# A post-norm block with ternary weights on eight cores: how the loads of w_up are issued, and how their last sums are made

## Chip, cores, metric

The kernel runs on the 8 cores of one Trainium2 chip. Each core works on its own 1024 of the 8192 rows and reads all weights; the cores exchange nothing. The metric is the device time of the slowest core in microseconds (us); every profile number is from one profiled execution.

## What is computed

Two steps on x = u of 8192 rows by 2048, each followed by a layer norm without gain or bias:

```python
x = layernorm(x + y1 + D_vec * x)          # y1 = x @ W_b_rank @ W_b_state, butterfly, @ W_c_rank @ W_c_model
up, gate = x @ wu.T, x @ wg.T               # 8192 x 2048 each
x = layernorm(x + (silu(up) * gate) @ wd.T)
# wu, wg, wd: ternary_quant(W): scale = mean(|W|) + 1e-8; q = clip(round(W / scale), -1, 1) * scale
```

The scale of a weight matrix is a mean over all of its 16.8 million entries, so nothing of it can be quantised before the whole matrix has been read once.

## The kernel before

The linear chain of the first step is folded into a matrix of rank 64. Each weight matrix is stored as 64 chunks of 128 x 2048 f32 (1 MB). The work of a core has these stages:

- **Sums of w_up, beside the first step.** SP issues the loads of all 64 chunks of w_up into eight buffers (slot0 to slot7, L226; the wait for a buffer's sum is `sum_waits`, L206 to L209), with the 8 tiles of u between them (L216). From the ninth load on, a load is issued when the sum of the chunk eight before is done, so eight loads are in flight. ScalarE (`w_sum`, L469, and L503 for half a chunk) and VectorE (DVE; L620, L660) sum absolute values of one chunk each into a column of acc_u. The order of chunks is such that the last ones loaded, chunks 0 to 7, stay in slot0 to slot7 and are quantised from there. The last chunk, number 7, comes in four quarters of 512 columns (L228), each with a semaphore of its own: ScalarE sums quarters 0 and 2 (L507), DVE quarters 1 and 3 (L664).
- **Total and thresholds of w_up.** TensorE waits for all sums and multiplies a matrix of ones by the 68 columns of acc_u (L394), DVE adds the 68 columns in PSUM to one (L678) and makes the thresholds (`threshold`, L667 to L675). Then DVE quantises chunk 0 in four pieces of 256, 256, 512 and 1024 columns (`quant`, L685 and L688), and chunk after chunk; chunks 8, 9, 10 and so on come through three buffers stq (L241). The loads of chunks 8, 9 and 10 stand on SP's queue right behind the four quarters.
- **Products with w_up.** TensorE takes 32 products of 512 columns for a chunk (L418), into one of four pairs of PSUM banks. For each chunk ScalarE applies silu into hid (L545); a chunk's bank is free when that is done. Between these activations ScalarE sums the chunks of w_gate (`chunk_sum`, L519) from four buffers which it loads itself (L511): two sums for each of the first seven chunks, then one, and none after chunks 16, 24, 32, 40 and 48. ScalarE issues the first two of these loads after its last sum of w_up; for the next two and before its first sum it waits until GpSimd has stored tiles 7 and 6 of z to HBM (z_scr, L289), which GpSimd issues after the thresholds.
- **Products with w_gate** (L418, DVE multiplies into hid, L726), with ScalarE summing w_down, and **products with w_down** (L427), layer norm and output.

Queue q1 of the profile holds SP's DMAs, q10 ScalarE's and q0 GpSimd's.

TensorE waits on its own sequence of semaphores ahead of the total (v_st, a_wst), and for the last copy of the transposed activations (a_sT).

Of the kernel before, what the change touches and what calls it, by code (L numbers as in the profile page):

```python
# [7 lines left out]
F32, BF16 = mybir.dt.float32, mybir.dt.bfloat16  # L8
AF = mybir.ActivationFunctionType
AXX = mybir.AxisListType.X  # L10
# [13 lines left out]
def build_core():  # L24
# [16 lines left out]
    EN = es.enter_context  # L41
# [31 lines left out]
    identb = EN(nc.sbuf_tensor("identb", [128, 128], BF16))  # L73
    ones = EN(nc.sbuf_tensor("ones", [128, 128], F32))
    hc = EN(nc.sbuf_tensor("hc", [128, 12], F32))
    acc_u = EN(nc.sbuf_tensor("acc_u", [128, 68], F32))
    acc_s = EN(nc.sbuf_tensor("acc_s", [128, 2 * EC], F32))
    accr = EN(nc.sbuf_tensor("accr", [128, 4], F32))
    bnst = EN(nc.sbuf_tensor("bnst", [128, TT * 24], F32))
# [124 lines left out]
    def sum_waits(e, i):  # L204

        if on_vector(i):  # L206
            e.wait_ge(v_st, vec.index(i) + 1)
        else:
            e.wait_ge(a_wst, sca.index(i) + 1)  # L209

    with nc.Block() as block:

        @block.sync
        def _(e):
# [3 lines left out]
            for i in range(EC):  # L218
                if i == 1:
                    load_u(0)  # L220
                if i % 6 == 0 and 0 < i < 6 * TT:
                    load_u(i // 6)
                if i >= 8:
                    sum_waits(e, i - 8)
                if i < EC - 1:
                    e.dma_start(out=slot[i % 8][:], in_=wu_in[sum_chunk(i)]).then_inc(d_w[i % 8], 16)  # L226
            for q in range(4):
# [5 lines left out]

            for n in stq_chunks:
                if n == RES:
                    e.wait_ge(t_y, 4 * TT)
                    e.wait_ge(t_sT, 2 * TT)
                    e.wait_ge(t_r, TT)
                if n >= RES + 3:
                    e.wait_ge(v_q, v_q_of(stq_chunks[stq_load(n) - 3]))  # L240
                e.dma_start(out=quant_src(n)[:], in_=chunk_src(n)).then_inc(d_q[stq_load(n) % 3], 16)  # L241

                if n == 133:
                    e.wait_ge(*mm_done(127))
                    load_z(0)
                if n == 140:
                    load_z(1)
                if n == 150:
                    e.wait_ge(a_st, 2 * EC)
                    load_z(2)  # L250
                if n == 181:
                    e.wait_ge(*mm_done(177))
                    load_z(3)
# [39 lines left out]
        def _(e):  # L293
# [95 lines left out]
                e.matmul(into[:, 0:1], ones[:], accr[:, m:m + 1], start=True, stop=True).then_inc(t_h, 1)  # L389


            e.wait_ge(v_st, len(vec) + 3)
            e.wait_ge(a_wst, len(sca) + 3)
            e.matmul(ps_r[:, 0:68], ones[:], acc_u[:, 0:68], start=True, stop=True).then_inc(t_h, 1)  # L394
            e.wait_ge(a_sT, 2 * TT)

            for n in range(2 * EC):

# [56 lines left out]
        def _(e):  # L455
# [49 lines left out]
            for q in (0, 2):  # L505
                e.wait_ge(d_l[q], 16)
                e.activation(out=junk[:, 1024 + 256 * q:1536 + 256 * q], in_=slot[7][:, 512 * q:512 * (q + 1)],  # L507
                             func=AF.Abs, accum_out=acc_u[:, 64 + q:65 + q]).then_inc(a_wst, 1)

            def load_sum(j):  # L510
                e.dma_start(out=gate_buf[sum_buf(j)][:], in_=sum_src(j)).then_inc(d_s[sum_buf(j)], 16)  # L511
# [61 lines left out]
        def _(e):  # L573
# [82 lines left out]
            for i in range(6 * TT, EC - 2, 2):  # L656
# [2 lines left out]
            e.wait_ge(d_w[6], 16 * 8)  # L659
            e.tensor_reduce(out=acc_u[:, 62:63], in_=slot[6][:, 0:1024], axis=AXX,  # L660
                            op=ALU.add, apply_absolute_value=True).then_inc(v_st, 1)
            for q in (1, 3):
                e.wait_ge(d_l[q], 16)
                e.tensor_reduce(out=acc_u[:, 64 + q:65 + q], in_=slot[7][:, 512 * q:512 * (q + 1)], axis=AXX,  # L664
                                op=ALU.add, apply_absolute_value=True).then_inc(v_st, 1)

            def threshold(m, total):  # L667
# [7 lines left out]
                e.wait_ge(v_h, 3 * m + 3)  # L675

            e.wait_ge(t_h, 1)
            e.tensor_reduce(out=accr[:, 0:1], in_=ps_r[:, 0:68], axis=AXX, op=ALU.add).then_inc(v_red, 1)  # L678
            e.wait_ge(v_red, 1)
            threshold(0, accr)  # L680

            def quant(n, lo=0, hi=CH):

# [136 lines left out]
```

## Time and profile before

| | us |
|---|---|
| median of 3 runs (1580.01 to 1580.92) | 1580.89 |
| the profiled execution | 1586.83 |
| its span on the slowest core, core 4, from first to last instruction | 1585.3 |
| TensorE busy in it | 1410.8 (89%) |
| VectorE busy | 947.0 (60%) |
| ScalarE busy | 484.3 (31%) |

The profiled execution took 1.5 us more than its span, and 5.9 us more than the median of the timed runs. TensorE is busy in 89% of the span and idle mostly in the stage of the sums of w_up. A busy share says nothing of which stage is bound by what; the rows below are read for that.

### The profile page before, as it was taken

How to read it: one execution, taken by the hardware profiler on the slowest of the kernel's cores; microseconds unless marked ns; L12 is line 12 of the kernel's file. 1: busy time of each engine (PE TensorE's matmuls, PEld its weight loads, DVE VectorE, ACT ScalarE, POOL GpSimd, SP SyncE). 2: the span in 40 equal slices, each digit the busy share in tenths (PEclk: the TensorE clock that was granted, in tenths of full speed). 3: DMA queues.
4: the chain of work that ended last, by engine and by line, in shares of the span. 5: the costliest groups of instructions: out<-in, count | busy, mean ns of one | idle time of the engine just before them, and what ended most of it. 6: DMA issues, size and time to landing. Idle time of an engine off the chain costs nothing.

```text
span 1585.3 us, 17181 instructions; the slowest of 8 cores (1582.6 to 1585.3 us)
## 1 busy us (share of the span) xinstructions
PE 1410.8 (89%) x6600; PEld 656.2 (41%) x6600; DVE 947.0 (60%) x725; ACT 484.3 (31%) x527; POOL 48.9 (3%) x47
## 2 busy tenths in 40 slices
PE   7333208999999999999999999999999999999997
PEld 3222103444444444444444444444444444444443
DVE  3755536555555455556776677667655755756675
ACT  2655433644444434423333333331011010000104
POOL 1222100000000000000000000000000000000000
PEclk9666558999999999999999999999999999999998
DMA  9999999999999999669999999995556644444645
GB/s 293 337 336 334 333 331 301 335 324 325 326 320 325 326 329 306 209 193 328 327 327 327 326 327 329 320 315 195 185 183 196 192 173 153 143 155 159 202 143 213
DMA packets 62738, 428.12 MB, mean 270 GB/s; under 512 B 6577, under 2 KB 6833, under 8 KB 11969
## 3 DMA queue, kind: packets, MB, share of 16 engines
q1 hardware_dynamic: 42464, 283.13, 54.1%
q10 hardware_dynamic: 19042, 135.51, 26.1%
q0 software_dynamic: 1152, 8.39, 1.3%
q8 instruction: 53, 0.87, 0.2%
q14 instruction: 27, 0.22, 0.0%
HBM read 410.23 MB, written 16.78 MB: 269 GB/s over the span
## 4 chain that ended last, share of the span: by engine, by line
PE 86%; DMA 10%; DVE 1%; issue 1%; ACT 1%; SPq 0%; ACTq 0%; DVEq 0%
PE ps L418 56%; PE ps L427 28%; DMA slot<-w_up 6%; DMA slot<-u 3%; PE ps_u L358 1%; DMA dv_s<-d_vec 1%; ACT slot L469 1%; PE ps_u L299 0%; PE ps_f L329 0%; PE ps_r L369 0%; DVE bnst L637 0%; DVE acc_u L620 0%; DVE slot L633 0%; PE ps_s L343 0%; PE ps_y L382 0%
## 5 line engine op out<-in xcount | busy, mean ns | idle before, releaser
L418 PE MATMUL ps<-s_fm,tern 128*128 128x512 bf16 x4096 | 886.3, 380 | 1.9 <-DVE tern L688 1.9
L418 PEld LDWEIGHTS ps<-s_fm,tern 128*128 128x128 bf16 x4096 | 401.2, 98 | 486.1 <-issue 4.6
L685 DVE TENSOR_SCALAR tern<-stq,hc 128x2048 bf16<-128x2048 f32 x178 | 229.0, 1286 | 450.5 <-PE ps L418 245.0
L688 DVE SCALAR_TENSOR_TENSOR tern<-stq,hc,tern 128x2048 bf16<-128x2048 f32 x178 | 418.6, 2352 | 18.6
L427 PE MATMUL ps<-tern,hid 128*128 128x512 bf16 x1920 | 414.7, 379 | 0.0
L519 ACT ACTIVATE sts<-sts 128x2048 f32<-128x2048 f32 x96 | 183.4, 1910 | 324.6 <-DMA sts<-w_down 262.7
L427 PEld LDWEIGHTS ps<-tern,hid 128*128 128x128 bf16 x1920 | 187.8, 98 | 226.8 <-issue 0.5
L559 ACT ACTIVATE z<-z,nmr,rstd 128x512 f32<-128x512 f32 x32 | 23.0, 800 | 390.6 <-DMA z<-z_scr 390.6
L545 ACT ACTIVATE hid<-ps,hc 128x1024 bf16<-128x1024 f32 x64 | 71.1, 1114 | 142.1 <-PE ps L418 129.2
L358 PE MATMUL ps_u<-ident_s,slot 128*128 128x128 f32 x128 | 30.6, 420 | 79.8 <-DMA slot<-u 75.0
L469 ACT ACTIVATE slot<-slot 128x2048 f32<-128x2048 f32 x37 | 70.5, 1911 | 56.8 <-DMA slot<-w_up 56.8
L726 DVE SCALAR_TENSOR_TENSOR hid<-ps,hc,hid 128x1024 bf16<-128x1024 f32 x64 | 81.8, 1279 | 0.0
L519 ACT ACTIVATE slot<-slot 128x2048 f32<-128x2048 f32 x30 | 57.2, 1908 | 47.4 <-DMA slot<-w_gate 45.5
L620 DVE TENSOR_REDUCE acc_u<-slot 128x1 f32<-128x2048 f32 x22 | 50.2, 2282 | 28.2 <-DMA slot<-w_up 28.1
L358 PEld LDWEIGHTS ps_u<-ident_s,slot 128*128 128x128 f32 x128 | 24.4, 220 | 87.0 <-issue 86.4
L394 PE MATMUL ps_r<-acc_u,ones 128*128 128x68 f32 x2 | 0.7, 436 | 54.6 <-DVE acc_u L664 54.6
L280 POOL TENSOR_TENSOR slot<-slot,dvb 128x512 f32<-128x512 f32 x32 | 39.6, 1268 | 108.6 <-PE ps_u L358 108.6
L628 DVE CAST rb<-ps_r 64x128 bf16<-64x128 f32 x8 | 2.3, 283 | 52.7 <-PE ps_r L369 52.7
L427 PE MATMUL ps<-ternx,hid 128*128 128x512 bf16 x128 | 27.8, 379 | 0.0
L694 DVE SCALAR_TENSOR_TENSOR z<-ps,hc,z 128x512 f32<-128x512 f32 x32 | 22.1, 745 | 6.9 <-PE ps L427 6.9
L487 ACT CAST ufm<-ps_u 128x512 bf16<-128x512 f32 x32 | 18.6, 585 | 24.2 <-PE ps_u L358 24.1
L633 DVE TENSOR_TENSOR slot<-slot,ps_y 128x512 f32<-128x512 f32 x32 | 20.7, 684 | 8.0 <-PE ps_y L382 6.7
(88 smaller groups left out, 325.1 us busy)
## 6 DMA issues: line engine op xcount, KB each, us to landing
sts<-w_down ACTq DMA_DIRECT2D x64, 1024.0 KB, 10.1
stq<-w_down SPq DMA_DIRECT2D x64, 1024.0 KB, 5.9
slot<-w_up SPq DMA_DIRECT2D x63, 1024.0 KB, 23.7
stq<-w_gate SPq DMA_DIRECT2D x62, 1024.0 KB, 10.2
stq<-w_up SPq DMA_DIRECT2D x56, 1024.0 KB, 15.2
sts<-w_gate ACTq DMA_DIRECT2D x34, 1024.0 KB, 20.1
slot<-w_gate ACTq DMA_DIRECT2D x30, 1024.0 KB, 24.1
slot<-u SPq DMA_DIRECT2D x8, 1024.0 KB, 28.3
```

What stands on the lines that cost most here:

```text
L280: e.tensor_tensor(out=slot[8 + t][:, 512 * q:512 * (q + 1)], in0=slot[8 + t][:, 512 * q:512 * (q + 1)], in1=dvb[:, 512 * q:512 * (q + 1)], ...
L358: tp = e.transpose(ps_u[k % 2][:, 128 * j:128 * (j + 1)], slot[8 + t][:, 128 * c:128 * (c + 1)], ident[:])
L418: mm = e.matmul(pp[:, 512 * h:512 * (h + 1)], tern[n % 3][:, 128 * c:128 * (c + 1)], s_fm[:, T * c + 512 * h:T * c + 512 * (h + 1)], start ...
L427: mm = e.matmul(ps[t // 2][:, 512 * (t % 2):512 * (t % 2 + 1)], hid[:, T * (4 * g + k) + 128 * t:T * (4 * g + k) + 128 * (t + 1)], tern_of ...
L469: e.activation(out=(w if i < EC - RES else junk)[:], in_=w[:], func=AF.Abs, accum_out=acc_u[:, i:i + 1]).then_inc(a_wst, 1)
L519: e.activation(out=hid[:, T * (EC - 2):T * EC] if EC - 2 <= j < EC else w[:], in_=w[:], func=AF.Abs, accum_out=acc_s[:, j:j + 1]).then_inc ...
L545: e.activation(out=hid[:, T * n:T * (n + 1)], in_=ps[n % 4][:], func=AF.Silu, scale=col(0, 2)).then_inc(a_silu, 1)
L559: e.activation(out=zb[b][:, 512 * t:512 * (t + 1)], in_=zb[b][:, 512 * t:512 * (t + 1)], func=AF.Identity, scale=rstd1[:, t:t + 1], bias=n ...
L620: e.tensor_reduce(out=acc_u[:, i:i + 1], in_=slot[i % 8][:], axis=AXX, op=ALU.add, apply_absolute_value=True).then_inc(v_st, 1)
L685: e.tensor_scalar(out=dst[:, lo:hi], in0=src[:, lo:hi], scalar1=col(m, 1), scalar2=None, op0=ALU.is_lt).then_inc(v_qa, 1)
L688: e.scalar_tensor_tensor(out=dst[:, lo:hi], in0=src[:, lo:hi], scalar=col(m, 0), in1=dst[:, lo:hi], op0=ALU.is_gt, op1=ALU.subtract).then_ ...
L726: e.scalar_tensor_tensor(out=hid[:, T * i:T * (i + 1)], in0=ps[i % 4][:], scalar=col(1, 2), in1=hid[:, T * i:T * (i + 1)], op0=ALU.mult, o ...
```

## The change

From the 45th load of w_up on (i = 44), SP also waits until the load two before has landed. SP issues the load of chunk 8 (and so all to be quantised behind it) only when all sums of w_up are done. The last quarter is split: DVE sums 256 of its columns and ScalarE the other 256, into a column 68 that is new. DVE adds the columns 0 to 63 in advance, into accr. TensorE accumulates accr and the columns 64 to 68 one after another into one column of PSUM, and the thresholds are made from that column. TensorE issues eight products of 512 columns of identb with s_fm before these, once the first quarter has landed, and six more behind them; their results, in ps3, are not used.

```diff
@@ block.sync
                 if i >= 8:
                     sum_waits(e, i - 8)
+                if i >= 44:
+                    e.wait_ge(d_w[(i - 2) % 8], 16 * ((i - 2) // 8 + 1))
                 if i < EC - 1:
                     e.dma_start(out=slot[i % 8][:], in_=wu_in[sum_chunk(i)]).then_inc(d_w[i % 8], 16)
...
                 if n == RES:
+                    e.wait_ge(v_st, len(vec) + 3)
+                    e.wait_ge(a_wst, len(sca) + 4)
                     e.wait_ge(t_y, 4 * TT)
@@ block.tensor
-            e.wait_ge(v_st, len(vec) + 3)
-            e.wait_ge(a_wst, len(sca) + 3)
-            e.matmul(ps_r[:, 0:68], ones[:], acc_u[:, 0:68], start=True, stop=True).then_inc(t_h, 1)
             e.wait_ge(a_sT, 2 * TT)
+
+            def keep_awake(k):
+                for i in range(k):
+                    e.matmul(ps[3][:, 0:512], identb[:], s_fm[:, 512 * i:512 * (i + 1)], start=True, stop=True)
+
+            e.wait_ge(d_l[0], 16)
+            keep_awake(8)
+            e.wait_ge(v_red, 1)
+            e.matmul(ps_r[:, 0:1], ones[:], accr[:, 0:1], start=True, stop=False)
+            for q in range(4):
+                if q % 2:
+                    e.wait_ge(v_st, len(vec) + 2 + q // 2)
+                else:
+                    e.wait_ge(a_wst, len(sca) + 2 + q // 2)
+                e.matmul(ps_r[:, 0:1], ones[:], acc_u[:, 64 + q:65 + q], start=False, stop=False)
+            e.wait_ge(a_wst, len(sca) + 4)
+            e.matmul(ps_r[:, 0:1], ones[:], acc_u[:, 68:69], start=False, stop=True).then_inc(t_h, 1)
+            keep_awake(6)
@@ block.scalar
+            e.wait_ge(d_l[3], 16)
+            e.wait_ge(a_wst, len(sca) + 1)
+            e.activation(out=junk[:, 0:256], in_=slot[7][:, 1792:2048], func=AF.Abs,
+                         accum_out=acc_u[:, 68:69]).then_inc(a_wst, 1)
@@ block.vector
+            e.wait_ge(v_st, len(vec) + 1)
+            e.wait_ge(a_wst, len(sca) + 1)
+            e.tensor_reduce(out=accr[:, 0:1], in_=acc_u[:, 0:64], axis=AXX, op=ALU.add).then_inc(v_red, 1)
             for q in (1, 3):
                 e.wait_ge(d_l[q], 16)
-                e.tensor_reduce(out=acc_u[:, 64 + q:65 + q], in_=slot[7][:, 512 * q:512 * (q + 1)], axis=AXX,
+                e.tensor_reduce(out=acc_u[:, 64 + q:65 + q],
+                                in_=slot[7][:, 512 * q:1024 if q == 1 else 1792], axis=AXX,
                                 op=ALU.add, apply_absolute_value=True).then_inc(v_st, 1)
...
             e.wait_ge(t_h, 1)
-            e.tensor_reduce(out=accr[:, 0:1], in_=ps_r[:, 0:68], axis=AXX, op=ALU.add).then_inc(v_red, 1)
-            e.wait_ge(v_red, 1)
-            threshold(0, accr)
+            threshold(0, ps_r)
```

## Rows read from the trace of the kernel before

**Rows 1.** The page: the chain of waits, share of the span by line

```profile
PE ps L418 56%; PE ps L427 28%; DMA slot<-w_up 6%; DMA slot<-u 3%; PE ps_u L358 1%; DMA dv_s<-d_vec 1%; ACT slot L469 1%; PE ps_u L299 0%; PE ps_f L329 0%; PE ps_r L369 0%; DVE bnst L637 0%; DVE acc_u L620 0%; DVE slot L633 0%; PE ps_s L343 0%; PE ps_y L382 0%
```

**Rows 2.** Windows, core 4: us, busy PE, PEld, DVE, ACT, POOL; PEclk, DMA share, GB/s

```profile
185.00:245.00 60.00, 2.53 (x18) 2.12 (x18) 23.16 (x19) 20.31 (x24) 0.07 (x1) 0.50 0.99 331
245.00:254.00 9.00, 8.50 (x31) 3.47 (x32) 8.58 (x10) 0.00 (x0) 1.19 (x2) 0.77 1.00 381
...
1200.00:1500.00 300.00, 300.00 (x1391) 136.00 (x1390) 186.37 (x133) 16.42 (x23) 0.00 (x0) 1.00 0.50 167
```

**Rows 3.** Chain in order of time, core 4: start us, us, what

```profile
218.19 23.69 DMA slot<-w_up
...
241.97 0.70 DVE acc_u L664
...
242.91 0.68 PE ps_r L394 x2
```

**Rows 4.** Timeline, core 4: start us, us, engine line op [idle before, releaser]

```profile
237.25 1.22 DVE L660 TENSOR_REDUCE acc_u<-slot 128x1 f32<-128x1024 f32 x1 [4.51 <-DMA slot<-w_up]
237.29 1.06 ACT L503 ACTIVATE junk<-slot 128x1024 bf16<-128x1024 f32 x1 [1.42 <-DMA slot<-w_up]
...
238.35 0.61 ACT L507 ACTIVATE junk<-slot 128x512 bf16<-128x512 f32 x1
...
238.87 0.19 ACT L507 ACTIVATION_READ_ACCUMULATOR junk<-slot 128x1 f32 x1
...
240.78 1.39 ACTq L511 DMA_DIRECT2D sts<-w_gate  x2
...
243.68 0.23 DVE L678 TENSOR_REDUCE accr<-ps_r 128x1 f32<-128x68 f32 x1 [1.03 <-PE ps_r L394]
244.02 0.15 DVE L669 TENSOR_SCALAR hc<-accr 128x1 f32<-128x1 f32 x1
...
244.40 0.35 DVE L685 TENSOR_SCALAR tern<-slot,hc 128x256 bf16<-128x256 f32 x1
...
245.50 16.66 PE L418 MATMUL ps<-s_fm,tern 128*128 128x512 bf16 x68 [1.93 <-DVE tern L688]
...
250.94 2.35 DVE L688 SCALAR_TENSOR_TENSOR tern<-slot,hc,tern 128x2048 bf16<-128x2048 f32 x1
...
261.41 1.29 DVE L685 TENSOR_SCALAR tern<-slot,hc 128x2048 bf16<-128x2048 f32 x1 [0.81 <-PE ps L418]
```

**Rows 5.** DMA, core 4: queue q1 from 0 to 242 us (packets, MB); window 255 to 260

```profile
q1 hardware_dynamic: 11095, 77.73, 96.6%
...
255.00:260.00 5.00, 5.00 (x25) 2.25 (x23) 4.90 (x3) 0.00 (x0) 0.00 (x0) 1.00 0.37 107
```

**Rows 6.** TensorE's waits, core 6 from 243 us; then timeline of core 4

```profile
PE ps L418 <- ACT hid L545: 2.3, 2, 1.4
...
379.68 2.12 ACT L545 ACTIVATE hid<-ps,hc 128x1024 bf16<-128x1024 f32 x2 [0.51 <-ACT sts L519]
...
385.73 1.29 DVE L685 TENSOR_SCALAR tern<-stq,hc 128x2048 bf16<-128x2048 f32 x1 [3.16 <-PE ps L418]
```

**Rows 7.** Span of core 6, with its mean granted clock

```profile
core 6: 1584.8 us, clock 0.945
```

**Rows 8.** The page's DMA issues of w_up; DMA of core 4 from 1400 to 1430

```profile
slot<-w_up SPq DMA_DIRECT2D x63, 1024.0 KB, 23.7
...
DMA  6999500005799700003799820003999820000698
GB/s 153 295 317 415 219 0 0 0 0 98 273 328 404 295 0 0 22 0 55 229 317 339 360 87 11 0 0 33 197 306 393 371 98 0 0 0 0 164 350 306
...
stq<-w_down SPq DMA_DIRECT2D x4, 1024.0 KB, 5.9
```

**Rows 9.** Timeline, core 4: the product of one column for the total of w_down

```profile
1117.70 0.28 PE L389 MATMUL ps<-accr,ones 128*128 128x1 f32 x2
1118.09 0.16 DVE L669 TENSOR_SCALAR hc<-ps 128x1 f32<-128x1 f32 x1 [2.08 <-PE ps L389]
```

More of the change, by code:

```diff
@@ L75, in build_core @@
     hc = EN(nc.sbuf_tensor("hc", [128, 12], F32))
-    acc_u = EN(nc.sbuf_tensor("acc_u", [128, 68], F32))
+    acc_u = EN(nc.sbuf_tensor("acc_u", [128, 69], F32))
     acc_s = EN(nc.sbuf_tensor("acc_s", [128, 2 * EC], F32))
```

## The prediction

> **What bounds the kernel now.** I read the chain of waits by line first. It is two things in turn: TensorE in the big products (L418, L427), and before them the transfers of w_up [rows 1]. The windows say where the one becomes the other: from 185 to 245 us TensorE does next to nothing while the DMA engines are busy for 0.99 of the time at 331 GB/s; from 1200 to 1500 TensorE is busy for all 300 us [rows 2]. So whatever moves the first product moves the end by as much, unless TensorE is made to wait later. The last pieces of the chain before that product are the last quarter of w_up, landed at 241.9 us, then a DVE sum, then the product with ones [rows 3]. The timeline has what follows up to the first product at 245.50 [rows 4].
>
> Two more views set the size. In the bytes moved up to 242 us, queue q1 has carried 77.73 MB [rows 5]. What the threshold needs of it is 64 chunks of w_up and 8 tiles of u, 72 x 1.0486 = 75.50 MB. The other **2.23 MB** are loads to be quantised, issued behind the last quarters: most DMA engines had ended their part of the last quarter and gone on, while the chunk waited for the hindmost. At 331 GB/s that is 6.7 us of transfer. The last view is TensorE's waits on every core after the start: core 6 waits 2.3 us in two goes for ScalarE's hid (L545) [rows 6]. ScalarE sums w_gate between its activations and is late because w_gate is. So on such a core TensorE already starts earlier than the transfers can keep up with. Core 4, whose span of 1585.3 us is the longest, doesn't wait: the two activations from 379.68 end at 381.80, the first of them by about 380.7, and the chunk that needs it starts when the chunk before ends, at 385.7 [rows 6]. It has 5.0 us to spare.
>
> **The parts of the change.**
>
> *Loads of w_up from the 45th on (L226).* The queue is held to two loads in flight; now it has eight, and a load takes 23.7 us from issue to landing, 19 loads and the quarters being affected [rows 8]. No bytes are removed. What can be gained is that engines no longer run ahead: the hindmost gets the shared bandwidth that the others used for later loads. Bounds: if nothing is shared 0, if all 2.23 MB turn into progress 6.7 us. Against sharing: with half the traffic, at a DMA share of 0.50, the engines move 167 GB/s, 334 at full share, no better than 331 [rows 2]; but that share counts the start of each load. For it: in slices of 0.75 us of loads that run alone, those at a share of 0.9 show 295 to 415 GB/s, most of them above 331 [rows 8], so an engine that isn't crowded can be faster by up to a quarter. I take 4.0 us, somewhat over the middle. Against it stands the depth. Alone, a load lands 5.9 us after its issue [rows 8]; two in flight give one per 2.95 us, and 1.0486 MB at 331 GB/s is one per 3.17 us. The margin is 7%. The last of the quarters is issued 2 to 3 us behind the first (SP takes 0.33 us and more for each), which I cost at nothing while the load before is still moving. Behind the new wait on SP are only these loads, since the loads of u are all issued before the 45th.
>
> The trace can't show which engine is last. The Trainium skill, DMA: Bandwidth & Descriptors (Latency and other measured facts), says that two of the 16 DMA engines are usually slower than the others, and ties this to GpSimd's descriptors. By that the term would be near 0, as the slow engine would be as slow with or without company.
>
> *Loads to be quantised held (before L241).* Three loads, 3.15 MB, wait for all sums. They are needed when the ninth chunk is quantised, at some 289 us (the fifth is at 261.4 [rows 4], four chunks of 6.9 later), and at 331 GB/s take 9.5 us: nothing on that path. But they now share the engines with two loads of w_gate and GpSimd's two stores of z_scr, which ScalarE waits for before its first sum of w_gate. 2.23 MB which used to be moved before 242 come behind, 6.7 us of transfer. Against it, from 255 to 260 us the engines had little to do, 107 GB/s for 331 [rows 5]: 1.1 MB or 3.4 us that now fill up. On the other hand everything is issued only after the last landing, with about 2.5 us of nearly empty engines (0.6 of sum, some 2 for a load to begin; the loads of w_gate went out at 240.78, before the last landing [rows 4]). Counted by bytes, then, w_gate comes 0 to 1 us earlier; counted by the hindmost engine it comes earlier by the 4.0 as well. I take **2.0 us** for the supply of w_gate, with -1 and 5 as ends.
>
> *Split last sums.* DVE's sum of 512 takes 0.70 us after the landing [rows 3]; 1024 take 1.22 and so 256 about 0.42 (2 x 0.70 - 1.22 = 0.18 is fixed, half the rest is 0.26). ScalarE's takes 0.61 for 512, 1.06 for 1024, so 0.39 for 256, and 0.19 more until its sum is read out [rows 4]: ScalarE is now the later, about 0.55 after landing with its reads overlapped. Gain 0.15.
>
> *The product with ones.* 68 columns took 0.68 and DVE summed them at 243.68, the thresholds starting at 244.02 [rows 3, 4]. Now the last piece has one column. Such a product, at 1117.70, takes 0.28, and DVE starts on it in PSUM at 1118.09, 0.39 after; the old one took 0.77 [rows 4, 9]. Gain 0.38, and 0.34 for DVE's sum. The sum of 64 columns that DVE does in advance lies between its landings, a few tenths of an us beside waits for transfers: nothing, unless the quarters land closer than now. In all quantising starts **0.85 us** earlier, the threshold's first read from PSUM costing a hundredth more.
>
> *Unused products.* The granted clock is 0.50 from 185 to 245 us, 1.2 GHz, and 0.77 over 245 to 254; with TensorE never idle it is 1.00, 2.4 GHz [rows 2]. In 9.0 us TensorE has done some 31 products where 300 us hold 1391, 0.216 each. With full clock at once the first chunk would take 32 x 0.216 = 6.9 us, but it waits for its pieces. The second chunk is the bound then: quantising starts at 244.40 and that chunk is ready at 250.94 + 2.35 = 253.29, 8.9 after. The first chunk ends now at about 254.55 (from 261.4, when the second's end releases DVE, less 6.9), 10.15 after. So 1.2 us are to be had. Ends: 0 if the clock doesn't rise, or falls back between the two sets; -1.0 if eight products at 0.43 (3.4 us) are not done when the last quarter's sum is. The six after the last sum last 1.3 at full clock, 2.6 at half, under 1.7 until the first piece is quantised; even late they cost less than the second chunk leaves free. I take 1.2.
>
> **The sum.** The first products' schedule moves by 4.0 + 0.85 + 1.2 = 6.05 us. Core 4 could use it (5.0 to spare and 2.0 more of supply): 1585.3 - 6.05 = 1579.3. A core that waits for w_gate already gains only what the supply gains: core 6, 1584.8 - 2.0 = 1582.8 [rows 7]. The slowest core is then core 6, 2.5 us below the 1585.3 of now. The profiled execution took 1586.83 with a span of 1585.3, the median of the runs is 1580.89; I take the difference to it: **1578.4 us**. About 0.2%, 3.2 us, is what a measurement of this kernel can tell from no change.
>
> **How it could go otherwise.**
>
> (A) *As worked out*, the gate sums capping the gain, 1 to 4 us: 1577 to 1580. For it: core 6 waits for ScalarE already, and core 4 is within 5.0 of it [rows 6]. Chance 0.42.
>
> (B) *The hindmost engine keeps its gain*, so that w_gate is early too by 5 or more: 5.5 on core 6, 6 to 8 on core 4: about 1574.9. For it: landing is what both phases wait for, and w_gate is spread over the same engines. Against: after the start seven loads and stores are in flight again, and engines run apart again. Chance 0.24.
>
> (C) *Slow engines are slow by themselves.* Then only 2.05 us remain, and w_gate's supply is earlier by 3.4 - 2.5 us at most or late by the gap: cores 1 and 6 stay where they are or a little above, 1580.5. The rule of the skill above would be this case. Chance 0.20.
>
> (D) *Two in flight starve the engines.* Place: SP's new wait. Price: if a load with one other in flight takes more than 6.34 us (2 x 3.17) from issue to landing, each of the 19 loads is late by half the excess. At 7.5 us this is 0.58 x 19 = 11 us, less 4 for engines kept together and 2 for the rest: 5 us slower, 1586. It decides from 7.0 us on, where the loss is 6. For it: 5.9 is with the engines half idle; here all are full, and engines drift apart within a load. Chance 0.14.
>
> The range takes A, C, the half of B next to A and the lower half of D: 1573.5 to 1584.0, with 0.2 left out. Faster by over 0.2%: all of B and four tenths of A, 0.41. Slower by as much: the greater part of D, 0.10. Within: 0.49. That SP's new wait never holds is excluded, as there are eight in flight now.
>
> **What the changed profile would show.** The first product before 241 us on core 4, and up to the last landing q1 with some 75.5 MB and none more. Loads 6 to 6.3 us from issue to landing, DMA share still 0.97 and more from 185 us on; a share of 0.9 is D. The last quarter landing at 238 is the 4.0; 242 is C. A granted clock near 1.00 in the first chunk, TensorE waiting there for DVE. Then waits of TensorE for ScalarE (L545 now) around 370 to 390 us on most cores, some us each: if they are missing and the end is earlier by 6, B is right. The prediction is wrong if the first product is earlier by under 2 us, or if w_gate's sums, not the start, have moved the wrong way.

## The result and the profile after

| | before | after |
|---|---|---|
| median of 5 runs, us | 1580.89 | 1597.02 |
| ratio, 95% interval | | 1.0102 [1.0086, 1.0118] |
| profiled execution, us | 1586.83 | 1596.19 |
| its longest span | 1585.3, core 4 | 1594.6, core 7 |

The changed kernel is slower by 1%, 16 us. The forecast was 1578.4 in a range of 1573.5 to 1584.0: wrong in sign, and outside the range. One of the five executions of after, of 1799.01 us with the four cores of one die at a mean granted clock of 0.83, stands outside the ratio, as such executions do in every ratio below.

First the page of after. In the chain of waits, the loads of w_gate have come in with 2% of the span beside w_up (against [rows 1]). The group of big products, L437 now, sat idle 10.8 us, 10.1 of them for ScalarE's hid. A load of w_up takes 20.5 us from issue to landing as the median of all 63, for 23.7 [rows 8].

```profile
PE ps L437 51%; PE ps L446 28%; DMA slot<-w_up 7%; DMA slot<-w_gate 2%; DMA slot<-u 2%; DMA z_scr<-slot 1%; ACT slot L542 1%; PE ps_u L362 1%; DMA dv_s<-d_vec 1%; ACT slot L488 1%; ACT sts L542 1%; PE ps_u L303 0%; PE ps_f L333 0%; DVE bnst L660 0%; PE ps_r L373 0%
...
L437 PE MATMUL ps<-s_fm,tern 128*128 128x512 bf16 x4096 | 888.1, 380 | 10.8 <-ACT hid L568 10.1
...
slot<-w_up SPq DMA_DIRECT2D x63, 1024.0 KB, 20.5
```

Spans by core, after. Before they lay within 1582.6 and 1585.3; now they are 1583.8 to 1594.6, and in each pair 0/1, 2/3, 4/5, 6/7 one core is late and the other is not.

```profile
core 0: 1592.4 us, clock 0.947
core 1: 1584.6 us, clock 0.945
core 2: 1585.6 us, clock 0.948
core 3: 1592.0 us, clock 0.942
core 4: 1583.8 us, clock 0.948
core 5: 1592.3 us, clock 0.945
core 6: 1586.8 us, clock 0.947
core 7: 1594.6 us, clock 0.945
```

The stage of the sums, core 4: the window of 180 to 236 us (columns as in [rows 2]), then what queue q1 moved up to 242 us (packets, MB, share of its engines' time).

```profile
180.00:236.00 56.00, 1.87 (x16) 1.63 (x16) 20.57 (x12) 18.62 (x19) 0.00 (x0) 0.50 0.91 306
```

```profile
q1 hardware_dynamic: 10800, 75.50, 92.0%
```

75.50 MB for 77.73 [rows 5]: nothing is loaded ahead of the last sum, as the edit says. But the engines are busy for 0.91 and move 306 GB/s, where the kernel before has 0.99 and 331 [rows 2].

Timeline of core 7 from the last loads to the first product (columns as in [rows 4]):

```profile
237.32 1.22 DVE L683 TENSOR_REDUCE acc_u<-slot 128x1 f32<-128x1024 f32 x1 [4.65 <-DMA slot<-w_up]
...
238.49 3.57 PE L400 MATMUL ps<-s_fm,identb 128*128 128x512 bf16 x8 [53.88 <-DMA slot<-w_up]
...
240.96 0.42 DVE L690 TENSOR_REDUCE acc_u<-slot 128x1 f32<-128x256 f32 x1 [1.15 <-DMA slot<-w_up]
...
241.85 0.37 PE L405 MATMUL ps_r<-accr,ones 128*128 128x1 f32 x2
...
242.08 1.03 PE L411 MATMUL ps_r<-acc_u,ones 128*128 128x1 f32 x8
...
242.97 0.36 PE L413 MATMUL ps_r<-acc_u,ones 128*128 128x1 f32 x2
...
243.20 1.45 PE L400 MATMUL ps<-s_fm,identb 128*128 128x512 bf16 x6
243.44 0.16 DVE L696 TENSOR_SCALAR hc<-ps_r 128x1 f32<-128x1 f32 x1 [2.07 <-PE ps_r L413]
...
244.94 2.00 PE L437 MATMUL ps<-s_fm,tern 128*128 128x512 bf16 x8 [0.29 <-DVE tern L713]
```

The eight unused products end at 242.06 (238.49 + 3.57), half a microsecond after the last piece has been summed; the one-column products come behind them (the ends of matmuls are modelled in the profile, so the first overlaps a little). From landing to thresholds it is 2.48 us here, against 2.05 in the same place before [rows 3, 4].

Later on the same core, ScalarE and TensorE:

```profile
266.43 1.91 ACT L542 ACTIVATE sts<-sts 128x2048 f32<-128x2048 f32 x1 [24.92 <-DMA z_scr<-slot]
...
318.62 7.07 PE L437 MATMUL ps<-s_fm,tern 128*128 128x512 bf16 x32 [2.85 <-ACT hid L568]
...
328.64 1.91 ACT L542 ACTIVATE slot<-slot 128x2048 f32<-128x2048 f32 x1 [6.84 <-DMA slot<-w_gate]
...
331.16 1.11 ACT L568 ACTIVATE hid<-ps,hc 128x1024 bf16<-128x1024 f32 x1 [0.51 <-ACT slot L542]
...
332.53 1.86 PE L437 MATMUL ps<-s_fm,tern 128*128 128x512 bf16 x4 [6.84 <-ACT hid L568]
```

Read it from the bottom: TensorE waits 6.84 us for an activation, which stands behind a sum of w_gate, which waited 6.84 us for its load. It is the activation of chunk 7; ScalarE's order puts 16 sums of w_gate ahead of it.

The long wait costs more than its length. Windows of the same core, behind the wait of 2.85 us and behind that of 6.84 us (columns as in [rows 2]):

```profile
318.60:325.60 7.00, 6.98 (x32) 3.05 (x32) 1.02 (x1) 2.00 (x2) 0.00 (x0) 1.00 1.02 352
```

```profile
332.50:337.00 4.50, 4.47 (x11) 1.60 (x12) 0.00 (x0) 2.54 (x3) 0.00 (x0) 0.50 0.98 339
```

Behind the second the granted clock is 0.50, and 11 products take the time of 21: some 2.5 us more, with what follows up to 345 us.

From the timelines of all eight cores, before and after (each core's last quarter is taken as landed when DVE starts to sum it):

| mean of 8 cores, us | before | after |
|---|---|---|
| last quarter landed | 240.3 | 239.9 |
| landing to thresholds | 2.05 | 2.90 |
| thresholds to quantising of the sixth chunk | 24.5 | 23.5 |
| TensorE's waits for ScalarE from 260 us on | 0.7 | 5.7 |
| span | 1584.0 | 1589.0 |

The landing looks unchanged because the profiled execution of before was itself 5.9 us above its median. In a second profile of before, of 1580.37 us on another chip (beside experiment 11 below), the landing is at 234.4. By that one the last quarter lands 5.5 us later with the change.

### The profile page after: what moved, and what is told of

Same layout as the page of the kernel before. It is cut to its first block, busy times and chain, and to the rows that moved or that the text cites. A ratio compares the mean times of both kernels' runs of the same rounds, so it can differ in the third digit from the quotient of the medians.

```text
span 1594.6 us, 17261 instructions; the slowest of 8 cores (1583.8 to 1594.6 us)
## 1 busy us (share of the span) xinstructions
PE 1419.0 (89%) x6624; PEld 658.8 (41%) x6624; DVE 946.9 (59%) x725; ACT 482.7 (30%) x529; POOL 49.4 (3%) x47
## 4 chain that ended last, share of the span: by engine, by line
PE 81%; DMA 13%; ACT 2%; DVE 1%; issue 1%; ACTq 0%; SPq 0%; DVEq 0%; POOL 0%; POOLq 0%
PE ps L437 51%; PE ps L446 28%; DMA slot<-w_up 7%; DMA slot<-w_gate 2%; DMA slot<-u 2%; DMA z_scr<-slot 1%; ACT slot L542 1%; PE ps_u L362 1%; DMA dv_s<-d_vec 1%; ACT slot L488 1%; ACT sts L542 1%; PE ps_u L303 0%; PE ps_f L333 0%; DVE bnst L660 0%; PE ps_r L373 0%
## 5 line engine op out<-in xcount | busy, mean ns | idle before, releaser
L437 PE MATMUL ps<-s_fm,tern 128*128 128x512 bf16 x4096 | 888.1, 380 | 10.8 <-ACT hid L568 10.1
L437 PEld LDWEIGHTS ps<-s_fm,tern 128*128 128x128 bf16 x4096 | 400.8, 98 | 497.3 <-issue 17.8
L400 PE MATMUL ps<-s_fm,identb 128*128 128x512 bf16 x14 | 5.0, 521 | 53.9 <-DMA slot<-w_up 53.9
L506 ACT CAST ufm<-ps_u 128x512 bf16<-128x512 f32 x32 | 18.5, 585 | 23.7 <-PE ps_u L362 23.7
## 6 DMA issues: line engine op xcount, KB each, us to landing
slot<-w_up SPq DMA_DIRECT2D x63, 1024.0 KB, 20.5
slot<-w_gate ACTq DMA_DIRECT2D x30, 1024.0 KB, 12.7
slot<-u SPq DMA_DIRECT2D x8, 1024.0 KB, 27.3
```

The source lines that it names most:

```text
L437: mm = e.matmul(pp[:, 512 * h:512 * (h + 1)], tern[n % 3][:, 128 * c:128 * (c + 1)], s_fm[:, T * c + 512 * h:T * c + 512 * (h + 1)], start ...
```

## The experiments

Two theories from here. **D**: with two in flight the engines starve, rival D of the prediction. **H**: the held loads make w_gate late; first I thought by competing with the stores of z_scr. The last sums and unused products are a third suspect. Ratios are against the kernel before on the same chip, with 95% intervals; "landed" and the like are means over eight cores of the profile.

**1. Two in flight alone** (before, and):

```diff
                 if i >= 8:
                     sum_waits(e, i - 8)
+                if i >= 44:
+                    e.wait_ge(d_w[(i - 2) % 8], 16 * ((i - 2) // 8 + 1))
```

> The kernel before with only the new wait on SP: loads of w_up from the 45th on issued when the load two before has landed; the loads to be quantised stay right behind the quarters. Theory D (depth: two in flight lower the rate from 331 to about 305 GB/s over some 70 us, 2.2 MB less by 242 us, which w_gate then lacks): most of the loss is here, 1588 to 1594, TensorE waiting for ScalarE 4 us and more on the slowest core. Theory H (held loads share the engines with the stores of z_scr and delay ScalarE's first sum): 1579 to 1583, first sum of w_gate at 259 to 262 us as before.

1.0063 [1.0042, 1.0084]. Slower. Core 4, DMA share and GB/s of a window, then the time of the loads issued in 190 to 236 us, from issue to landing:

```profile
180.00:236.00 56.00, 1.86 (x16) 1.63 (x16) 20.77 (x12) 18.24 (x20) 0.00 (x0) 0.50 0.89 296
```

```profile
DMA to landing us min/median/max: 6.4/7.1/7.7
```

The last column of the window is 296 GB/s for 331. 7.1 us against the 6.34 that two in flight can bear: half of the excess, 0.38, times 19 loads is 7.2 us. But core 4 has the longest loads; the medians of the eight cores are 6.6 to 7.1, 6.84 in the mean, which makes 4.7 us. The last quarter lands at 243.8, 8.3 us later than in experiment 4 on the same chip. It is D's mechanism, and it costs more than D's formula. TensorE's waits for ScalarE are 3.1 us at the most, less than the 4 expected: the loss is the landing.

**2. The held loads alone** (before, and):

```diff
                 if n == RES:
+                    e.wait_ge(v_st, len(vec) + 3)
+                    e.wait_ge(a_wst, len(sca) + 3)
                     e.wait_ge(t_y, 4 * TT)
```

> The kernel before with only the held loads to be quantised. Theory H: 1588 to 1596, ScalarE's first sum of w_gate at 265 us or later on the slow cores, TensorE waiting for ScalarE near 330 us for 5 us and more. Theory D: 1579 to 1584, because the rate up to the last landing stays at 331 GB/s and that landing comes earlier by what is no longer moved ahead, if engines share.

1.0052 [1.0035, 1.0069]. Slower as well, though the last quarter lands at 235.1, no later than the 235.5 of experiment 4 on the same chip. The loss is in TensorE's waits, 5.5 us in the mean of the cores; on core 7 (us in total, times, longest):

```profile
PE ps L420 <- ACT hid L547: 7.8, 2, 6.1
```

The slowest core of this profile is core 1, with 1591.0 us. It waits 5.4 us by the same view, and 4.0 more that the profile puts down to DVE, though the activation had ended only 0.3 us before TensorE went on (312.97 + 1.11):

```profile
312.97 1.11 ACT L547 ACTIVATE hid<-ps,hc 128x1024 bf16<-128x1024 f32 x1 [0.51 <-ACT sts L521]
```

```profile
314.34 9.93 PE L420 MATMUL ps<-s_fm,tern 128*128 128x512 bf16 x32 [3.98 <-DVE tern L690]
```

The 32 products behind that wait take 9.93 us for some 7, as the granted clock is 0.50 up to 318 us. ScalarE's first sum is at 257 to 262 us, on no core at the 265 that I expected by H; the waits come all the same.

Core 4, DMA in 40 slices of 0.375 us from 225 to 240 (busy tenths, GB/s):

```profile
DMA  9797696997987866544110000000000008899999
GB/s 350 240 333 273 229 268 268 317 229 246 262 284 257 300 268 235 224 169 180 71 44 27 27 22 27 22 16 0 0 0 0 0 22 262 350 459 415 371 306 240
```

Here one sees what the held loads buy. From 232.6 to 234.8 us the share is under a tenth and the rate 22 to 27 GB/s, which I take for one engine of the 16, the hindmost (the view does not tell them apart). A sixteenth of 331 is 20.7: alone, it is faster than the mean engine in company by 30% at best, often by less. And from 235 to 237 nothing moves at all.

**3. Both:** edits 1 and 2 together, before SP's 45th load and before the load of chunk 8.

```diff
+                if i >= 44:
+                    e.wait_ge(d_w[(i - 2) % 8], 16 * ((i - 2) // 8 + 1))
...
                 if n == RES:
+                    e.wait_ge(v_st, len(vec) + 3)
+                    e.wait_ge(a_wst, len(sca) + 3)
```

> Both waits on SP, the last sums as before. Both theories: within 2 us of the changed kernel (1595 to 1599). If a theory of the unused products (TensorE is still at them when the last sum is done) holds a share, this is faster than the changed kernel by that, up to 1.5 us, and thresholds come 2.05 us after the last landing as before, for 2.3 to 4.0 in the changed kernel.

1.0091 [1.0072, 1.0111], waits of 1.1 to 8.8 us a core. 0.63 and 0.52 make 1.15 added up; within the intervals the two losses add up, and together they are the changed kernel's 1.02%.

**4. Last sums and unused products alone**: the changed kernel without those two.

```diff
-                if i >= 44:
-                    e.wait_ge(d_w[(i - 2) % 8], 16 * ((i - 2) // 8 + 1))
...
                 if n == RES:
-                    e.wait_ge(v_st, len(vec) + 3)
-                    e.wait_ge(a_wst, len(sca) + 4)
```

> The kernel before with only the TensorE, ScalarE and DVE parts: split last quarter, one-column products, eight and six unused products. My prediction's terms: quantising 0.85 us and the second chunk 2.05 us earlier, but w_gate's supply caps it on cores that wait: 1579 to 1581. With the chain of small products and the eight at half clock as long as in the changed kernel's profile: thresholds 2.3 to 3 us after the last landing, the second chunk 0 to 0.8 us earlier, 1580 to 1582.

0.9994 [0.9984, 1.0005]: no difference. Landing to thresholds takes 2.3 to 4.05 us, 3.3 in the mean (before 2.05), and the sixth chunk is quantised 24.0 us after the thresholds (before 24.5 and, in the second profile, 25.0). What the products gain at the clock they lose, and a little more, ahead of the thresholds; the rest is too small for the ratio to tell.

**5. The same without the first eight products:**

```diff
             e.wait_ge(d_l[0], 16)
-            keep_awake(8)
```

> The TensorE, ScalarE and DVE parts alone, without the eight unused products; the six behind the sums stay. If the eight at half clock were what delayed the thresholds, these come 1.3 to 1.8 us after the last landing on every core (2.05 before, 2.3 to 4.0 with the eight). The six then start at half clock, take 2.6 us and keep the first product waiting by up to 0.8 us. Time 0 to 2 us below the kernel before on the same chip; with the other theory (the twelve small products in a row are what costs) thresholds stay 2.3 us or more after the landing.

1.0009 [1.0000, 1.0018]. Landing to thresholds is 1.66 to 1.74 now, but the six products behind it run at the lower clock and stand in the first product's way. Core 4, TensorE:

```profile
237.53 2.34 PE L396 MATMUL ps<-s_fm,identb 128*128 128x512 bf16 x5
239.66 5.61 PE L432 MATMUL ps<-s_fm,tern 128*128 128x512 bf16 x18
```

Landing to the sixth chunk is 25.9 us all the same, for 27.3 in experiment 4. That this doesn't show in the time may have another reason: core 1, the slowest of this profile with 1583.8 us, waits 5.3 us for ScalarE at 321 us, and no core waits in experiment 4's.

**6. Held until the stores of z_scr have landed too:**

```diff
                 if n == RES:
+                    e.wait_ge(v_st, len(vec) + 3)
+                    e.wait_ge(a_wst, len(sca) + 3)
+                    e.wait_ge(d_st[7], 16)
+                    e.wait_ge(d_st[6], 16)
```

> The kernel before with the loads to be quantised held until all sums are done and GpSimd's first two stores of z_scr have landed too. If the held loads do harm because they share the engines with those stores and the first loads of w_gate (theory H): ScalarE's first sum some 15 us after the last landing for 21 to 27 with the plain hold, TensorE's waits near 325 us gone or under 2 us, time within 2 us of the kernel before. If it is the bytes not moved before the last landing (2.2 MB, 6.7 us) whatever their order: first sum earlier, but w_gate short near 325 us all the same, waits of 4 us and more there, 5 us or more slower.

1.0063 [1.0048, 1.0079]. A miss for my form of H. ScalarE's first sum does come early, 15 to 17 us after the landing instead of 21 to 26 in experiment 2, so the stores were freed. Yet the waits near 330 us are longer. Core 0:

```profile
251.49 1.91 ACT L523 ACTIVATE sts<-sts 128x2048 f32<-128x2048 f32 x1 [15.97 <-DMA z_scr<-slot]
```

```profile
PE ps L422 <- ACT hid L549: 10.2, 2, 8.4
```

So it is not who goes first after the landing. What is left is how much has to be moved between the landing and 330 us. The issues show it, core 7, from 236 to 326 us: first experiment 2, then the kernel before (of experiment 11). Columns: count, size, median us to landing.

```profile
slot<-w_gate ACTq DMA_DIRECT2D x10, 1024.0 KB, 12.4
sts<-w_gate ACTq DMA_DIRECT2D x9, 1024.0 KB, 15.6
stq<-w_up SPq DMA_DIRECT2D x9, 1024.0 KB, 12.9
z_scr<-slot POOLq DMA_DIRECT2D x3, 1024.0 KB, 15.8
```

```profile
slot<-w_gate ACTq DMA_DIRECT2D x10, 1024.0 KB, 8.6
sts<-w_gate ACTq DMA_DIRECT2D x10, 1024.0 KB, 10.6
stq<-w_up SPq DMA_DIRECT2D x6, 1024.0 KB, 12.6
z_scr<-slot POOLq DMA_DIRECT2D x3, 1024.0 KB, 15.0
```

Nine loads to be quantised in place of six. Before, the three had been issued behind the quarters, and engines that had finished their part moved 2.23 MB of theirs at no cost [rows 5]; now 3.15 MB more must pass in a stretch that was full already.

**7. Four in flight** (before, and):

```diff
+                if i >= 44:
+                    e.wait_ge(d_w[(i - 4) % 8], 16 * ((i - 4) // 8 + 1))
```

> The kernel before with the new wait on SP looking four loads back instead of two. Theory D (too little in flight to bridge start and differences between engines): rate from 180 to 236 us back at 325 GB/s and over for 300 to 309 with two, time within 2 us of the kernel before. If any coupling of the engines costs the same, the rate stays under 315 GB/s and the time is 8 us and more above.

1.0004 [0.9994, 1.0013]. 334 GB/s in 180 to 236 us, 12.6 us from issue to landing for 4 x 3.17 = 12.7: four in flight keep the engines as busy as eight. And it gains nothing.

**8. ScalarE's first two sums of w_gate ahead of its wait for the stores:**

```diff
+            chunk_sum(0)
+            chunk_sum(1)
             e.wait_ge(d_st[7], 16)
             load_sum(2)
             e.wait_ge(d_st[6], 16)
             load_sum(3)
-            chunk_sum(0)
-            chunk_sum(1)
```

> The kernel before with ScalarE's first two sums of w_gate put ahead of its wait for the stores of z_scr instead of behind it; it fills the window from 255 to 260 us in which the engines moved 107 GB/s. If w_gate's supply is what caps the slow cores: first sum at some 252 to 256 us, TensorE's waits for ScalarE (2.3 us on core 6 before) gone, 0 to 2.5 us below the kernel before. If not, no difference.

1.0039 [1.0025, 1.0053]. Slower. The first sum is at 248 to 249 us, in experiment 7 on the same chip at 256 to 259, and yet core 6 waits 9.1 us near 311 and 326, core 2 4.5, core 1 5.8 and core 7 4.0 at 324 (this one put down to DVE, as in experiment 2). A sum made earlier issues its next load earlier, but loads 2 and 3 went out only behind both sums and the stores, at 257.8 on core 6. From 236 to 326 us the cores of this run move 27.3 to 28.9 MB, those of experiment 7 29.1 to 29.7. Fewer bytes by the same due time fit the count of experiment 6, but moving only the loads was not tried; the cause stays open.

**9 and 10. The sums of w_gate spread**, in the changed kernel and in the kernel before:

```diff
-                for _ in range(2 if n < 7 else 0 if n in (16, 24, 32, 40, 48) else 1):
+                for _ in range(2 if n in (24, 40) else 1):
```

With this, 9 sums instead of 16 stand ahead of the activation of chunk 7. If H is a count of bytes by a due time, TensorE's waits must go, and what is left of the changed kernel's loss is D's.

> The changed kernel with ScalarE's sums of w_gate spread out: one after each chunk (two after chunks 24 and 40, none left out), for two after each of the first seven and none after 16, 24, 32, 40 and 48. By silu of chunk 7 ScalarE then needs 9 sums of w_gate for 16, 7 MB or 22 us of transfer less. If the loss is bytes that w_gate lacks near 330 us, TensorE's waits (9 to 10 us on the slow cores) go, and what is left is the later start of the products: 2 to 6 us above the kernel before. If the waits stay at 5 us and more, it isn't the bytes.

> The kernel before with the same spread sums. Bytes theory: the small waits for ScalarE (2.3 us on core 6) go, 0 to 2.5 us below the kernel before, and none later, as 56 chunks at 6.9 us take 386 us, in which 331 GB/s move 122 MB for some 120 needed. Against: with supply and need this close in the long run, waits near 500 to 640 us, up to 5 us slower.

9: 1.0036 [1.0022, 1.0050]. The waits near 330 us are gone on all cores; 1.7 us at the most remain, near 275. The last quarter lands at 240.1, 5.7 us later than in the second profile of before, and the mean span is 5.9 longer. 10: 0.9995 [0.9984, 1.0006], no wait of TensorE for ScalarE.

**11. The held loads with spread sums** (edits 2 and 10), and the kernel before once more, on the same chip:

> The kernel before with the held loads and the spread sums. The hold alone cost 0.52%, with 5 to 8 us of TensorE's waits, while its quarters landed 2.7 us after the chunk before them for 3.9 to 5.3 otherwise. With the need put off, the waits go and this gain stays: 1 to 3 us below the kernel before. If engines don't speed up at all when others idle, no gain: within 1 us of the kernel with spread sums alone.

> The kernel before once more, for a profile on the same chip as these runs: chunk 6's halves summed at some 232 us and the last quarter landed at some 236 to 237 us, if the two-in-flight kernels (238.5 and 241 to 245) are late by their loads and not by the chip; 236 and 240 to 242 if it is the chip.

0.9985 [0.9975, 0.9996], after 1.0052 in experiment 2. The last quarter lands at 233.3; in experiment 10 at 235.0, and in the second profile of before, which is the same up to there, at 234.4. That makes the gain of the held loads 1.7 or 1.1 us, of one profile each; the ratios of 10 and 11 are too close to tell them apart. In the second profile of before the half chunks before the quarters are summed at 230.2, in 9 at 236.8: two in flight cost 6.6 us up to there.

**12. The best parts**: held loads, spread sums, split last quarter, one-column products; no unused products, no new wait ahead of the 45th load. Against experiment 4:

```diff
                 if n == RES:
+                    e.wait_ge(v_st, len(vec) + 3)
+                    e.wait_ge(a_wst, len(sca) + 4)
...
-            keep_awake(8)
...
-            keep_awake(6)
...
-                for _ in range(2 if n < 7 else 0 if n in (16, 24, 32, 40, 48) else 1):
+                for _ in range(2 if n in (24, 40) else 1):
```

> Held loads, spread sums of w_gate, split last quarter and one-column products; no unused products at all, no wait for loads in flight. From the run without the first eight, thresholds 1.7 us after the last landing for 2.05; without the six behind, the first product 1.5 us after the thresholds, 3.2 after the landing for 3.5. First chunks at half clock as in the kernel before. 0.3 us below the kernel with held loads and spread sums (0.9985 of the kernel before), which is less than the measurement tells.

0.9968 [0.9956, 0.9980], the lowest ratio. It is faster than both kernels. That it is faster than experiment 11 is not shown, as they ran on different chips, and on this one the kernel before takes 1586.9 us, 4 to 6 more than on the others. Landing to thresholds 1.9 us. Core 4:

```profile
234.70 0.56 PE L402 MATMUL ps_r<-accr,ones 128*128 128x1 f32 x2 [48.95 <-DVE accr L683]
...
235.12 1.85 PE L408 MATMUL ps_r<-acc_u,ones 128*128 128x1 f32 x8
...
235.59 0.42 DVE L686 TENSOR_REDUCE acc_u<-slot 128x1 f32<-128x256 f32 x1 [0.45 <-DMA slot<-w_up]
...
236.82 0.56 PE L410 MATMUL ps_r<-acc_u,ones 128*128 128x1 f32 x2
237.50 0.16 DVE L692 TENSOR_SCALAR hc<-ps_r 128x1 f32<-128x1 f32 x1 [1.49 <-PE ps_r L410]
```

At the granted clock of 0.50 a one-column product takes 0.56 us, twice the 0.28 that I read at full clock [rows 9], and more than one of them is left after the last sum.

**13. The same with unused products issued early**: eight when load 61 lands, three at the first quarter, six behind.

```diff
+            e.wait_ge(d_w[5], 16 * 8)
+            keep_awake(8)
             e.wait_ge(d_l[0], 16)
+            keep_awake(3)
...
+            keep_awake(6)
```

> The same with unused products that start earlier: eight when the load before last of the whole chunks has landed (some 6 us before the last landing), three when the first quarter has, six behind the last sum. My term of 1.2 us for the clock, if nothing waits for the products: granted clock 1.00 in the first chunk, thresholds 1.4 to 1.8 us after the landing, the second chunk's first product 1 us earlier against the landing than without; 0.5 to 1.5 us below the run without products. If the clock falls back in between, no gain and the first product late by up to 0.8 us.

0.9974 [0.9963, 0.9984]: no better than 12. It isn't that the products fail. Landing to thresholds falls to 1.26 us, and the sixth chunk is quantised 23.7 us after the thresholds for 24.6 in 12: together 1.5 us earlier, and the mean span is earlier by 1.5, 1577.7 for 1579.2. But the longest span is 1579.8 for 1580.1. Core 6, the last one:

```profile
PE ps L437 <- ACT hid L568: 3.0, 1, 3.0
```

That wait is at 270 us, for the activation of chunk 0, which stands behind the first two sums of w_gate. Five cores wait there, three in 12. So the core with the least supply seems to set the time and to gain nothing by starting sooner; this rests on one profile each.

**14. Three in flight, spread sums** (before, with the edit of 10, and):

```diff
+                if i >= 44:
+                    e.wait_ge(d_w[(i - 3) % 8], 16 * ((i - 3) // 8 + 1))
```

> The kernel before with spread sums and a wait that looks three loads back. With the start of a load (some 2 us between issue and the first bytes) as the cause, three loads cover it: rate from 155 us on back at 330 GB/s and over, chunk 6 landed within 1 us of the kernel before. With engines drifting apart as the cause, half of the loss of two in flight stays: rate 315 to 325, chunk 6 landed 2 to 4 us late, 2 to 4 us slower.

0.9996 [0.9986, 1.0005]. 9.6 us from issue to landing for 3 x 3.17 = 9.5: just at its limit. The rate is 313 to 324 GB/s, and the half chunks are summed at 235.5 for 233.1 in 12 and 13 on the same chip, late by what drifting engines were expected to cost. The time, expected 2 to 4 us longer, is that of the kernel before, of which there is no profile on this chip. Three is no gain either.

## Why the prediction was wrong

**What held.** The view of the kernel was right in its frame: the first product's time moves the end, and w_gate caps what can be gained. The 75.50 MB were right, on every core. The term of the clock was nearly right: 1.2 us predicted, 1.0 measured from thresholds to the sixth chunk (23.5 for 24.5; 1.4 against the second profile of before). The bound named for it, DVE's quantising, is the one seen: up to the fifth chunk, 16.61 us after the thresholds, DVE waits for TensorE on one core only.

**The step that failed first: the depth, costed at nothing.** I set a lone load's 5.9 us against the 6.34 that two may take and called 7% a margin. The lone load ran on engines that were half idle. With another load in flight it is 6.6 us (core 4 after) to 7.1 (experiment 1), and the stage runs at 296 to 306 GB/s for 334. Rival D had the mechanism and a formula: half the excess times 19 loads. At the cores' mean of 6.84 us this gives 4.7 us, at core 4's 7.1 it gives 7.2; the landing of experiment 1 is 8.3 us behind that of experiment 4 on the same chip (243.8 and 235.5), and that of the changed kernel 5.5 behind the second profile of before, with the gain of the held loads in it. So D's chance, 0.14, was too low and its price too small; what the formula leaves out stays open. The note that engines drift apart within a load stood in the text as "for it" and should have weighed more than a margin read where nothing else moved. And the view which showed the 23.7 us of a load among eight [rows 8] showed in the same way that a load's time is set by what shares the engines.

**The second: w_gate's supply, +2.0 us, was -5 to -10 on the late cores.** I asked when the held loads were needed, found time to spare, and then compared the arrival of the first loads of w_gate. The question was how many bytes must be there by the tightest due time, the moment at which TensorE needs what depends on them. That is the activation of chunk 7, with 16 chunks of w_gate ahead of it. Up to it the engines have no hole to speak of, so 2.23 MB that are no longer moved ahead of the landing cost 6.7 us of transfer there. I had that number, and set the hole of 3.4 us against it. Two things were wrong with the hole. It was read on core 4, where it is deepest: in 255 to 260 us, 107 GB/s there, 241 on core 7 and 195 or more on six of the eight. And filling it did not raise the rate by as much on the others. In 246 to 260 us, after, DMA share and GB/s (the last two columns) on cores 7 and 6:

```profile
246.00:260.00 14.00, 13.56 (x62) 5.68 (x61) 13.48 (x10) 0.00 (x0) 0.00 (x0) 1.00 0.96 290
```

```profile
246.00:260.00 14.00, 13.74 (x63) 5.95 (x63) 13.46 (x10) 0.00 (x0) 0.00 (x0) 1.00 1.00 361
```

Before, the same windows have 338 GB/s at a share of 0.90 and 312 at 0.87. The sum of the two cores is 650 before and 651 after. Here the share rose and the bytes did not; they only went from one core to its neighbour. In the mean of all eight cores it is 312 GB/s before and 328 after, 0.22 MB a core in 14 us, where I had put 1.1 MB; only core 4 itself gets that (279 and 360 GB/s). The place was off too: I looked for the waits at 370 to 390 us, where core 4 had 5.0 us to spare [rows 6], and they came near 330, where core 6's two of before had stood (at 329.6 and 338.1 us; the times are not in [rows 6]). And I had no term for the clock, which falls to 0.50 behind a long wait and costs some 2.5 us more on core 7.

**The third: the hindmost engine, 4.0 us.** Experiment 11 gives 1.7 against 10, and 1.1 against the second profile of before. The slices of experiment 2 fit this: left alone, what I take for one engine moves 22 to 27 GB/s, for the 20.7 of the mean engine in company. So it was nearer to rival C. The rule that I set beside it, two of the 16 engines usually slower than the rest, in the Trainium skill, DMA: Bandwidth & Descriptors (Latency and other measured facts), agrees with this in direction: by the 1.1 to 1.7 us, a late engine stays nearly as late without company. The Trainium skill's page calls the tie to GpSimd's descriptors a best guess; here GpSimd's queue q0 moved nothing up to 242 us on core 4 before, while 2.23 MB ran ahead of the last load. Which engine was the late one these traces do not show.

**The fourth: the last sums and the products with ones.** 0.85 us predicted, and experiment 13 measures 2.05 - 1.26 = 0.79. But only there, where most cores have the clock up when they run (core 6: four passes in 0.72 us). With the clock down they bring 0.15 (experiment 12), as a product takes 0.56 us and not 0.28. In the changed kernel they stand behind eight unused products, and it is 0.85 worse instead (2.90 for 2.05). That end, -1.0, was in the prediction, with its condition: eight products at 0.43 not done when the last sum is. The condition could have been worked out: I expected the quarters to land close together once engines were kept in step, and 3.57 us is longer than the 2.5 between the start of these products and the last landing on core 7.

**Put together**, on the slowest core against the second profile of before: landing 6.4 us later (240.96 for 234.53 on core 7), thresholds 0.4 later on top, the first chunks 0.8 faster (23.5 for 24.3 on this core), TensorE's waits 10.1, the clock behind them some 2.5: 18.6. The last product ends 19.1 later, at 1585.7 for 1566.6. What follows it takes 8.9 us for 11.3, for a reason that is not shown, so that the span is 16.7 longer, 1594.6 for 1577.9. The two profiles are of different chips, so the last microsecond of this means little.

**Shown and open.** That each of the two waits on SP costs some half per cent by itself is shown (1, 2), that they roughly add up too (3). That the second one's cost comes through w_gate's due times is shown by moving the due times (9, 11). That it is the missing bytes and not the stores: 6 takes away the stores' competition and keeps the loss; the bytes are counted, not varied. Open: why 8 is slower; whether two in flight lose by late issue or by engines held back, and so why D's formula gives too little; what three in flight cost.

## What to carry to other kernels

In a stage bound by transfers, a load that runs ahead while something waits for the hindmost engine is not waste: before holding it back, count all bytes by the tightest due time behind it, on the core with the least room, and look first at whether that due time can be moved. A window of loads must cover what a load takes beside others, not alone: read it from the trace where the engines are full, and leave the drift between the engines some room. Work that only keeps the clock up has to be over before the chain needs the engine, and it runs at the low clock itself.

## What was not expected of the hardware

- **DMA share is not a rate.** In the same 14 us of one execution it is 0.96 with 290 GB/s on core 7 and 1.00 with 361 on core 6.
- **One core of a pair loses.** After the landing in the changed kernel, 246 to 260 us, cores 0, 3, 5 and 7 move 284 to 294 GB/s, cores 1, 2, 4 and 6 354 to 384; these four have the short spans, the others the long ones. In other runs of it others are late, still mostly one to a pair.
- **In flight, issue to landing, rate** (core 4, 180 or 190 to 236 us, on several chips): two, 6.6 to 7.1 us and 296 to 306 GB/s; three, 9.6 and 314; four, 12.6 and 334; eight, 22.7 and 334.
- **The granted clock** was 0.50, 1.2 GHz, until the unused products, and what eight of them did to it differed by core. On core 7 the eight took 3.57 us and the six behind them 1.45, 0.24 each, at 2.4 GHz. On core 3 the eight took 3.57 as well, but the eight passes of one column behind them took 1.85 us where core 7 had 1.03: the clock was still down, and the thresholds came 4.0 us after the landing. In experiment 13 the six took 1.46 us on core 6 and 2.72 on core 4.
- **The granted clock falls again behind a long wait.** On core 7 of the changed kernel it is 1.00 behind a wait of 2.85 us and 0.50 for the 4.5 us behind one of 6.84.
